# Solve matmuls in column groups, own blocks without a mask, joint heads in narrow blocks, and two kinds of score units alternating within a step

### What is the reference?

```python
logits = einsum('bhqd,bhkd->bhqk', q, k) * scale          # 4 batches, 16 heads of 16, s = 1024
probs = softmax(logits + causal_mask)
L = eye(s) - tril(probs, -1)
rhs = diagonal(probs)[..., None] * v
A = solve_triangular(L, rhs, lower=True)
```

### Which lines change?

`ps_g` gets a second half and another layout. The leaf products of heads 0, 1, 2, 3 (modulo 4) are written to partitions 0, 32, 64, 96, where all heads of a leaf wrote to the same 32 partitions. The sum of right side and partial product, which VectorE formed with one add, is formed in PSUM: four matmuls with the identity put the right side there first. VectorE copies rows and right side out with four instructions each, one for each column group. The mask matmul of the own blocks is dropped; entries above the diagonal are then not zero, and no later step reads them. Blocks 0 and 1 of a pair of batches measure four heads in one unit, blocks 2 and 3 two. The measuring units are spread among the score units of the step, where they stood behind them.

```diff
+def heads_at_once(p):
+    return (4, 4, 2, 2, 1, 1, 1, 1)[p % TPB]
...
-        return [Task("measure", p, h) for h in range(HEADS2)]
+        n = heads_at_once(p)
+        return [Task("measure", p, h) for h in range(0, HEADS2, n)]
...
-        units += ahead[:3] + [Task("turn_shift", p)] + ahead[3:12] + own(p) + ahead[12:15] + [Task("leaves", p)]
-        return units + ahead[15:] + [Task("log", p + 1), Task("turn_shift", p + 1)]
+        units += ahead[:1] + [Task("turn_shift", p)] + ahead[1:4] + own(p) + ahead[4:5] + [Task("leaves", p)]
+        return units + ahead[5:] + [Task("log", p + 1), Task("turn_shift", p + 1)]
...
-            units += late[:len(late) - len(last)] + measured(p + 2)
+            units += spread(measured(p + 2), late[:len(late) - len(last)])
...
-        ps_g = ps("ps_g", [P, HEADS2, HD])
+        ps_g = ps("ps_g", [P, 4, 8, HD])
...
+        def leaf_of(c):
+            return ps_g[c * LEAF:(c + 1) * LEAF, 0]
+        def side_of(c):
+            return ps_g[c * LEAF:(c + 1) * LEAF, 1]
...
                 def row_max(t):
-                    dve.tensor_reduce(neg_max[:, t.p % 2, t.a:t.a + 1], room(t)[:, 0:W], AX, ALU.max,
+                    dve.tensor_reduce(neg_max[:, t.p % 2, t.a:t.a + n],
+                                      room(t).rearrange("p (n w) -> p n w", n=n)[:, :, 0:W], AX, ALU.max,
                                       negate=True).then_inc(m["maxed"], 1)
...
                 def right_side(p, q):
-                    dve.tensor_tensor(rhs[r], ps_g[r], rhs[r], ALU.add).then_inc(m["rhs_ready"], 1)
+                    for c in range(4):
+                        last = dve.tensor_copy(rhs[r].rearrange("p (g c) d -> p c g d", c=4)[:, c], side_of(c))
+                    last.then_inc(m["rhs_ready"], 1)
                 def keep_rows(p, q):
-                    dve.tensor_copy(a_half(p)[r], ps_g[r].rearrange("p h d -> p (h d)")
-                                    ).then_inc(m["rows_copied"], 1)
+                    for c in range(4):
+                        last = dve.tensor_copy(a_half(p)[r].rearrange("p (g c d) -> p c g d", c=4, d=HD)[:, c],
+                                               leaf_of(c))
+                    last.then_inc(m["rows_copied"], 1)
...
                 def sum_exp(t, n):
-                    act.activation(room(t)[:, 0:W], room(t)[:, 0:W], ACT.Exp, bias=neg_max[:, t.p % 2, t.a:t.a + 1],
-                                   accum_out=total[:, t.p % 2, t.a:t.a + 1]).then_inc(m["expd"], 1)
+                    for k in range(heads_at_once(t.p)):
+                        out, h = room(t)[:, k * step:k * step + W], t.a + k
+                        last = act.activation(out, out, ACT.Exp, bias=neg_max[:, t.p % 2, h:h + 1],
+                                              accum_out=total[:, t.p % 2, h:h + 1])
+                    last.then_inc(m["expd"], 1)
...
                 def own(t):
-                        pe.matmul(out, k_all[:, 8 * t.a + h, i * P:(i + 1) * P], q_blk[:, p % 3, 8 * t.a + h, :],
-                                  start=True, stop=False)
-                        mm = pe.matmul(out, bias_b[:], eye_b[:], start=False, stop=True)
+                        mm = pe.matmul(out, k_all[:, 8 * t.a + h, i * P:(i + 1) * P], q_blk[:, p % 3, 8 * t.a + h, :],
+                                       start=True, stop=True)
...
                 def solve_leaf(p, q):
+                    if q < 3:
+                        r2 = rows_of(q + 1)
+                        for c in range(4):
+                            pe.matmul(side_of(c), eye[:, r2], rhs[:].rearrange("p (g c) d -> p c g d", c=4)[:, c],
+                                      start=True, stop=False, skip_group_check=True)
                     for h in range(HEADS2):
-                        mm = pe.matmul(ps_g[r, h, :], inverse_T[r, :, h], rhs[r, h, :], start=True, stop=True)
+                        mm = pe.matmul(leaf_of(h % 4)[:, h // 4], inverse_T[r, :, h], rhs[r, h, :], start=(q == 3),
+                                       stop=True, skip_group_check=True)
                     mm.then_inc(m["rows_done"], 1)
                 def partial(p, q):
-                        mm = pe.matmul(ps_g[r2, h, :], own_T[p % 2][0:(q + 1) * LEAF, h, r2],
-                                       a_of(p, p % NB, h)[0:(q + 1) * LEAF], start=True, stop=True)
+                        mm = pe.matmul(side_of(h % 4)[:, h // 4], own_T[p % 2][0:(q + 1) * LEAF, h, r2],
+                                       a_of(p, p % NB, h)[0:(q + 1) * LEAF], start=False, stop=True,
+                                       skip_group_check=True)
```

More of the change, by code:

```diff
@@ L1172, in row_max @@
                 def row_max(t):
-                    W = (t.p % NB + 1) * P
+                    W, n = (t.p % NB + 1) * P, heads_at_once(t.p)
                     dve.wait_ge(m["scored"], SCORED[t])
-                    dve.tensor_reduce(neg_max[:, t.p % 2, t.a:t.a + 1], room(t)[:, 0:W], AX, ALU.max,
+                    dve.tensor_reduce(neg_max[:, t.p % 2, t.a:t.a + n],
+                                      room(t).rearrange("p (n w) -> p n w", n=n)[:, :, 0:W], AX, ALU.max,
                                       negate=True).then_inc(m["maxed"], 1)
@@ L1294, in sum_exp @@
                 def sum_exp(t, n):
-                    W = (t.p % NB + 1) * P
+                    W, step = (t.p % NB + 1) * P, SEQ // heads_at_once(t.p)
                     act.wait_ge(m["maxed"], n)
-                    act.activation(room(t)[:, 0:W], room(t)[:, 0:W], ACT.Exp, bias=neg_max[:, t.p % 2, t.a:t.a + 1],
-                                   accum_out=total[:, t.p % 2, t.a:t.a + 1]).then_inc(m["expd"], 1)
+                    for k in range(heads_at_once(t.p)):
[3 more added lines that the diff above has]
+                    last.then_inc(m["expd"], 1)
                 def logarithm(p):
@@ L1352, in measure @@
                 def measure(t):
-                    p, n = t.p, t.a
-                    W = (p % NB + 1) * P
-                    if n == 0:
+                    p = t.p
+                    W, step = (p % NB + 1) * P, SEQ // heads_at_once(p)
+                    if t.a == 0:
                         pe.wait_ge(q_loaded[p % 3], (p // 3 + 1) * 16 * NSLOT * 2)
-                    if p % NB == 0 and n % 8 == 0:
-                        pe.wait_ge(k_loaded[n // 8], (p // NB + 1) * 16 * NSLOT)
+                    if p % NB == 0 and t.a % 8 == 0:
+                        pe.wait_ge(k_loaded[t.a // 8], (p // NB + 1) * 16 * NSLOT)
                     free(t)
[L1360 to L1366, removed]
+                    for k in range(heads_at_once(p)):
+                        out, h = room(t)[:, k * step:k * step + W], t.a + k
+                        for c in range(0, W, 512):
+                            w = min(512, W - c)
+                            own = c + w == W
+                            mm = pe.matmul(out[:, c:c + w], q_blk[0:KROWS, p % 3, h, :],
+                                           k_all[0:KROWS, h, c:c + w], start=True, stop=not own)
+                            if own:
+                                mm = pe.matmul(out[:, W - P:W], eye_b[:], bias_b[:], start=False, stop=True)
                     mm.then_inc(m["scored"], 1)
```

### Where does the old version spend its time?

One profiled execution on the slowest core, in us unless ns is written; L12 is line 12 of the kernel. 1 busy time (PEld: TensorE's weight loads), 2 busy tenths in 40 slices (PEclk: granted clock), 3 DMA queues, 4 the chain that ended last, 5 costly groups with the idle time before them and its releaser, 6 DMA issues. The chain is left out here.

```text
span 2959.2 us, 51219 instructions
## 1 busy us (share of the span) xinstructions
PE 2449.7 (83%) x20920; PEld 1678.9 (57%) x20920; DVE 1380.7 (47%) x2802; ACT 1025.7 (35%) x1954; POOL 855.7 (29%) x1440
## 2 busy tenths in 40 slices
PE   7988699956554788888887588888888789999996
PEld 4666456533322666566575466655657656666664
DVE  5777533335454445544523554455452524333442
ACT  2222111112134455545643344555553212112110
POOL 2444211124224444441340653334314300000000
PEclk9999899978765555666675556666757789999998
DMA  2000000021761101000053111010000220000001
GB/s 78 1 1 1 33 1 0 0 76 64 122 103 12 13 12 13 2 13 13 8 66 38 12 12 13 12 12 2 2 2 2 63 68 1 1 0 0 0 0 57
DMA packets 92504, 68.59 MB, mean 23 GB/s; under 512 B 56483, under 2 KB 83619, under 8 KB 92163
## 3 DMA queue, kind: packets, MB, share of 16 engines
q1 hardware_dynamic: 88736, 59.08, 10.3%
q10 hardware_dynamic: 3555, 6.49, 1.7%
HBM read 43.99 MB, written 20.97 MB: 22 GB/s over the span
## 5 line engine op out<-in xcount | busy, mean ns | idle before, releaser
L1297 ACT ACTIVATE att_ps_s<-att_ps_s,att_neg_max 128x256 f32<-128x256 f32 (+7 forms) x512 | 364.7, 712 | 355.6 <-DVE att_neg_max L1175 351.9
L1363 PE MATMUL att_ps_s<-k_all,att_q_blk 96*128 96x512 bf16 (+3 forms) x768 | 315.4, 493 | 122.4 <-ACT att_ps_s L1297 98.9
L1175 DVE TENSOR_REDUCE att_neg_max<-att_ps_s 128x1 f32<-128x256 f32 (+7 forms) x512 | 368.0, 754 | 83.3 <-PE att_ps_s L1366 78.3
L1161 POOL TENSOR_TENSOR att_outer<-att_leaf,att_inverse 128x31 f32<-128x31 f32 (+15 forms) x496 | 249.5, 503 | 318.5 <-DVE att_leaf L1211 280.8
L1434 PE MATMUL att_ps_g<-att_rhs,att_inverse_T 32*32 32x16 f32 x4096 | 243.9, 209 | 43.2 <-DVE att_inverse_T L1217 37.8
L1165 POOL TENSOR_TENSOR att_inverse<-att_inverse,att_outer 128x31 f32<-128x31 f32 (+15 forms) x496 | 266.3, 537 | 38.9
L1434 PEld LDWEIGHTS att_ps_g<-att_rhs,att_inverse_T 32*32 32x32 f32 x4096 | 237.2, 145 | 60.1 <-DVE att_inverse_T L1217 40.9
L1811 PE MATMUL moe_ps_y<-moe_w,moe_hT 128*128 128x256 f32 x1152 | 263.8, 382 | 3.1 <-DVE moe_hT L1698 3.1
L1811 PEld LDWEIGHTS moe_ps_y<-moe_w,moe_hT 128*128 128x128 f32 x1152 | 220.4, 192 | 65.2 <-issue 32.5
L1709 DVE SCALAR_TENSOR_TENSOR moe_acc<-moe_ps_y,moe_comb,moe_acc 128x256 f32<-128x256 f32 x256 | 106.2, 477 | 289.7 <-PE moe_ps_y L1811 289.7
L1795 PE MATMUL moe_ps_h<-moe_xT,moe_w 128*128 128x512 f32 x512 | 232.8, 598 | 0.0
(11 more groups left out here) (216 smaller groups left out, 3783.4 us busy)
## 6 DMA issues: line engine op xcount, KB each, us to landing
qk_parts<-rot_stage SPq DMA_DIRECT2D x8, 1536.0 KB, 5.9
att_q_blk<-qk_parts SPq DMA_DIRECT2D x192, 64.0 KB, 4.3
k_all<-qk_parts ACTq DMA_DIRECT2D x24, 256.0 KB, 23.6
k_all<-qk_parts SPq DMA_DIRECT2D x24, 256.0 KB, 9.4
x_rest<-x_sb SPq DMA_DIRECT2D x1, 4096.0 KB, 18.3
x_sb<-x_rest SPq DMA_DIRECT2D x8, 512.0 KB, 4.3
moe_w<-in_L_ffn_w SPq DMA_DIRECT2D x16, 256.0 KB, 5.4
out_x<-x_sb SPq DMA_DIRECT2D x4, 1024.0 KB, 8.4
```

What stands on the lines that cost most here:

```text
L1161: pool.tensor_tensor(t, leaf[:, k + 1:LEAF, k].unsqueeze(2).broadcast_to([P, below, w]), inverse[:, k, 0:w].unsqueeze(1).broadcast_to([P, ...
L1175: dve.tensor_reduce(neg_max[:, t.p % 2, t.a:t.a + 1], room(t)[:, 0:W], AX, ALU.max, negate=True).then_inc(m["maxed"], 1)
L1297: act.activation(room(t)[:, 0:W], room(t)[:, 0:W], ACT.Exp, bias=neg_max[:, t.p % 2, t.a:t.a + 1], accum_out=total[:, t.p % 2, t.a:t.a + 1 ...
L1363: mm = pe.matmul(room(t)[:, c:c + w], q_blk[0:KROWS, p % 3, n, :], k_all[0:KROWS, n, c:c + w], start=True, stop=not own)
```

### What were the times without the change?

| | before |
|---|---|
| time, median of 3 | 2958.76 us (2957.36 to 2963.85) |
| the profiled execution, its time and its span | 2961.01 us and 2959.2 us |
| TensorE matmul, busy | 2449.7 us (83%) |
| VectorE, busy | 1380.7 us (47%) |
| ScalarE, busy | 1025.7 us (35%) |
| GpSimd, busy | 855.7 us (29%) |
| mean granted TensorE clock | 0.778 of full speed |

### Faster or slower?

Faster: a run takes 7.1% less time than it did.

The changed kernel takes 2748.82 us (median of 4, 2744.58 to 2754.53) against 2958.06 us of the kernel before in the same comparison: a ratio of 0.929, 95% interval 0.9269 to 0.9311, or 209 us less. The profiled execution has a span of 2747.5 us; its mean granted TensorE clock is 0.802 where it was 0.778.

The account below looks back on a forecast made before the run. TensorE was taken as the limit for most of the solve. Terms of -165 - 95 + 20 + 20 - 50 = -270 us, discounted by a quarter to -205 us, gave 2755 us, range 2640 to 2870 us.

Parts of the forecast that it names:

- Leaf matmuls in column groups: Leaf and partial products in the solve: about 33 ns each in column groups, 7168 x 23 ns, about 165 us less.
- issue and weight loads: Leaf and partial products in the solve: what was said to limit them at about 33 ns each in column groups.
- Identity matmuls, 20 us, and copies, 20 us: Leaf chain: 384 identity instructions add 20 us; four copies for one add 0.45 us at 112 places, half hidden, 20 us.
- No mask on own blocks: Own blocks' scores in the solve: dropping the mask matmuls takes away 95 us.
- this lower clock: TensorE: with more gaps its clock may be granted still lower; one reason for discounting the summed gain by a quarter.
- Alternating units and joint heads: Measuring scores in the solve: half of TensorE's 98.9 us wait for ScalarE's Exp goes, 50 us less.
- The discount by a quarter: Whole sum: -270 us cut to -205 us for waits on GpSimd's inverse, VectorE and ScalarE, and a lower clock.
- The way to the other side: Solve: 32-row matmuls not side by side, lower clock, leaf chain 60 us longer: about 2990 us; chance of slower 0.05.

### Why was the prediction right, and where its sum was not?

The forecast of 2755 us (2640 to 2870) was met by 2748.8 us, 209 us less than before, and its main cause is the one that acted: small leaf and partial matmuls, written to four column groups in turn, run side by side. That alone, put on the kernel before, gives 2761.9 us, which is 199 us less. The proof that it is the running side by side: with only the order of heads altered, so that eight neighbours share a group, the changed kernel takes 2928.6 us, and the leaf products' busy time goes from 98 us back to 206 us. That the forecast lies within 7 us of the time is luck: the gain of the leaves was put some 75 us too low, the mask 70 us and the task list 60 us too high, and the three errors nearly cancelled with the discount. Term by term:

**Leaf matmuls in column groups: forecast 165 us less, with 40 us added for identity matmuls and longer copies, so 125 us net; measured 199 us.** This term was too small. About 33 ns were taken for each instruction, a figure that was not worked out from any row; it was 24 ns for leaf and 15 ns for partial products, so that 402 us of busy time became 143 us. The estimate leaned on matmuls that move 128 columns and cost 54 ns each; those with 16 columns cost less. That issue and weight loads set the limit, as the forecast had it, no run shows. The Trainium skill, "TensorE: Matmul & The Clock Gate", section "Why this matters for your kernels", says that outputs put at partitions 32j each land in a group of their own and run concurrently. The traces agree (24 ns each in place of 60), and the run with the altered order, at 50 ns each, shows that it takes neighbours in the queue, not only the layout.

**Identity matmuls, 20 us, and copies, 20 us:** the identity matmuls have 27 us of busy time. Four copies took 1.19 us for one instruction's 0.70 us, at 112 places, which is 55 us of VectorE's time. VectorE's busy time rose by 53 us with the leaf part alone. The forecast's own figures, 0.45 us at 112 places with half of it hidden, give 25 us and not 20. How much of either lies on the path over the whole solve was not measured apart. At its end, where nothing else runs, nothing is hidden: with the altered order of heads one link of the chain takes 9.44 us against 8.99 us before, though its products are 1.12 us shorter, so identity matmuls and copies add 1.57 us. In the changed kernel the link takes 5.79 us all the same. The Trainium skill, "VectorE: DVE Perf Modes", section "The TRN2 errata — SBUF-src ops pay a fixed extra latency per instruction", gives (N + 151) / 0.96 ns for an fp32 add, as measured at 512 and 2048 elements. The trace agrees for the add of 512 elements that was replaced: 690 ns, where the formula gives 691 ns. That formula is stated for adds; taken for the copies of 128 elements too, that section of the Trainium skill gives an estimate of 291 ns. The runs show 287 ns for them.

**No mask on own blocks: forecast 95 us less; measured 24 us (2773.2 us with the mask put back).** This term was four times too large. The 95 us were the busy time of the mask matmuls as a group, but each of them runs while a score matmul is running, and the score matmuls showed the same time. What TensorE is freed of is the distance from one start to the next, 0.106 us at a granted clock of 0.50 (1.2 GHz) and 0.058 us at 1.00 (2.4 GHz), as one own unit with the mask shows that begins at the lower and ends at the higher level: 512 of them are 30 to 54 us. The own blocks' matmuls together cover 89.4 us with the mask and 51.0 us without it, 38 us less, and about a third of that was given back: the rest of TensorE's work takes longer without the mask, at a lower granted clock (0.802 against 0.809 in the two profiled executions). TensorE's busy time as a whole differs by 25.6 us. The forecast had named this lower clock as a thing to fear, and here it showed.

**Alternating units and joint heads: forecast 50 us less; measured 10 us more (2738.4 us with both put back).** This term had the wrong sign. The two parts pull against each other. Joint heads gain 33 us (2781.9 us without them), in the steps that measure narrow blocks. The alternating order loses 30 us: with the old order alone put back the kernel takes 2718.5 us, 30 us faster than the change. The forecast counted on half of TensorE's waits for ScalarE at the measuring scores; these rose from 98.9 to 127.0 us. They fall, to 90.8 us, only with joint heads and without alternation. Even so the gain of joint heads is not in the waits: with them TensorE's busy time in the solve falls by 37 us, and its idle time as a whole does not. Alternation costs idle time. A measuring unit needs VectorE and then ScalarE before its room is free, and all engines follow one list: where VectorE was late by the 7.6 us of turning the leaves, the Exp of a score unit that was ready waited behind the Exp of the measuring unit, and TensorE found no free room for 7.56 us. That this is what happens in most of the solve is argued from totals: ScalarE's wait for maxima is 357.5 us in the alternating order and 250.1 us without.

**The discount by a quarter, because waits of the other engines would show:** they did. Of the leaf part alone 268 us of busy time became 199 us, a quarter less; of the whole change 325 us became 209 us, over a third less, and TensorE's idle time in the solve rose by 113 us. The wait for the inverse rose from 37.8 to 67.7 us and that for ScalarE's Exp from 98.9 to 127.0 us. The lower clock that the discount also feared came with the missing mask, but not for the change as a whole: the mean granted clock in the solve rose from 0.62 to 0.65.

**The way to the other side, 2990 us, needed small matmuls that do not run side by side.** When they were kept from it by order, the kernel still took 2928.6 us, 33 us less than the kernel before, with the missing mask in it. Its products were still shorter than before (50 and 43 ns each, where it was 60 and 51), so the case that was feared did not quite come about.

Put one on the other, from the 2961.3 us of the kernel before beside these runs: leaves -199.5 us (to 2761.9), no mask -23.5 us (to 2738.4), joint heads -19.9 us (to 2718.5), alternating order +30.3 us (to 2748.8). In another sequence the last two differ: alternation first costs 43.5 us, and joint heads then gain 33.1 us.

### What carries over to other kernels?

Small matmuls that fill a quarter of the array's columns are worth spreading over the four column groups, but it is the order in the queue that brings the gain: give each neighbour another group. Don't take the busy time of a group of matmuls as what its removal saves when it alternates with another group; take the distance between starts, and look at the granted clock before and after: here it fell a little when the mask's matmuls left. Before alternating two kinds of units, look at which engines each must pass and at the buffers they share: a unit that passes more engines can hold up the short one behind it, and here that cost 30 us. Joining small units of one kind took 20 to 33 us off, and that gain showed in TensorE's busy time and not in its waits.

### What was not expected of the hardware?

At the end of the solve, with the same layout and instruction count, 64 leaf instructions took 1.40 to 1.55 us with the groups in turn and 3.22 us with one group after another. The starts in the traces, all in stretches with a granted clock of 0.50, show how. With the groups in turn the 64 partial products start in fours, mostly 7, 7, 6 and 33 ns apart, so four of them take 53 ns. In the kernel before, where all share a group, nearly each start is 53 to 54 ns behind the last. With one group after another the distance is 53 to 54 ns too, except behind each of the three changes of group, where one of 6 ns, one of some 47 ns and five of some 27 ns follow; so even there 64 partial products took 3.03 us and not 3.59 us.

In the solve the granted clock rose (0.62 to 0.65) though TensorE was busy for a smaller share of it (70% after, 82% before). With one group after another, the same instructions in another order, it was 0.61. It was 0.66 with the mask put back, and with the old task list 0.65 with the mask and 0.62 without it; joint heads brought it back from 0.62 to 0.65. What in these kernels sets it was not tried apart.
